# Four layers with float32r pairs: first chunk split between two engines, small transfers moved, second weight ahead of w3

**Trace summary.** The page is one execution under the profiler, slowest core; times in us unless marked ns, Lnnn a source line. Parts: engine busy times, 40 slices in busy tenths (PEclk is TensorE's granted clock), DMA queues, the critical chain, the costliest instruction groups (busy, mean ns, idle before and its releaser), DMA issues.

```text
span 97.5 us, 1676 instructions
## 1 busy us (share of the span) xinstructions
PE 92.5 (95%) x514; PEld 76.6 (79%) x514; DVE 68.0 (70%) x116; ACT 54.4 (56%) x100; POOL 53.9 (55%) x66
## 2 busy tenths in 40 slices
PE   3999999999999999999999999999999999999960
PEld 3757788889898898978888888888888888888830
DVE  2041699996499996999977876885877867714530
ACT  2353589990899506895565457448448447235200
POOL 5830600000695999949999695693892920915000
PEclk9999999999999999999999999999999999999998
DMA  1899999869999998943028839749551060110203
GB/s 45 233 286 292 386 390 297 253 226 286 337 330 357 371 372 269 316 168 111 12 108 230 321 126 235 304 150 312 200 185 44 3 217 15 55 52 0 86 22 108
DMA packets 8942, 19.78 MB, mean 203 GB/s; under 512 B 998, under 2 KB 2278, under 8 KB 8934
## 3 DMA queue, kind: packets, MB, share of 16 engines
q1 hardware_dynamic: 8688, 19.54, 59.6%
q0 software_dynamic: 96, 0.01, 0.6%
q10 hardware_dynamic: 150, 0.13, 0.4%
HBM read 17.58 MB, written 2.10 MB: 202 GB/s over the span
## 4 chain that ended last, share of the span: by engine, by line
PE 90%; DMA 4%; ACT 1%; DVEq 1%; POOL 0%; issue 0%; DVE 0%; POOLq 0%
PE bank L638 9%; PE bank L601 8%; PE bank L602 8%; PE bank L646 8%; PE bank L639 8%; PE bank L606 8%; PE bank L547 5%; PE bank L550 5%; PE bank L553 4%; PE bank L661 4%; PE bank L575 4%; PE bank L563 4%; DMA w_raw<-w0T_dram 4%; PE bank L565 4%; PE bank L564 4%; PE bank L616 4%
## 5 line engine op out<-in xcount | busy, mean ns | idle before, releaser
L408 DVE TENSOR_TENSOR x_lo<-x_raw,x_hi 128x512 fp32r<-128x512 f32 (+1 forms) x16 | 15.5, 984 | 9.8 <-ACT x_hi L287 7.7
L243 POOL TENSOR_TENSOR b_cat<-ab_raw,b_cat 32x512 fp32r<-32x512 f32 x8 | 12.8, 1604 | 14.4 <-ACT b_cat L318 14.4
L408 DVE TENSOR_TENSOR w_lo<-w_raw,w_hi 128x512 fp32r<-128x512 f32 (+1 forms) x16 | 15.7, 998 | 2.4 <-ACT w_hi L305 2.4
L249 POOL TENSOR_TENSOR w_raw<-w_raw,identity_halo 128x256 f32<-128x256 f32 x8 | 7.0, 883 | 13.4 <-DMA w_raw<-w1T_dram 13.4
L638 PE MATMUL bank<-w_hi,x2T_hi 128*128 128x512 f32 x32 | 13.6, 426 | 0.0
L639 PE MATMUL bank<-w_lo,x2T_hi 128*128 128x512 f32 x32 | 12.6, 393 | 0.0
L249 POOL TENSOR_TENSOR x_raw<-x_raw,identity_halo 128x256 f32<-128x256 f32 x8 | 11.5, 1452 | 1.2 <-DMA x_raw<-w1T_dram 1.2
L352 ACT CAST x2T_hi<-bank 128x512 fp32r<-128x512 f32 x8 | 4.7, 589 | 8.5 <-PE bank L616 8.5
L222 POOL TENSOR_TENSOR w_raw<-w_raw,identity_halo 128x128 f32<-128x128 f32 x8 | 6.2, 788 | 4.8 <-DMA w_raw<-w0T_dram 4.8
L646 PE MATMUL bank<-w_hi,x2T_lo 128*128 128x512 f32 x32 | 8.8, 395 | 0.0
L305 ACT CAST x_hi<-x_raw 128x1024 fp32r<-128x1024 f32 x8 | 8.4, 1054 | 0.5 <-POOL x_raw L249 0.5
(11 more groups left out here) (84 smaller groups left out, 227.5 us busy)
## 6 DMA issues: line engine op xcount, KB each, us to landing
w_raw<-w1T_dram SPq DMA_DIRECT2D x8, 512.0 KB, 6.2
x_raw<-w1T_dram SPq DMA_DIRECT2D x8, 512.0 KB, 5.2
ab_raw<-ab_dram SPq DMA_DIRECT2D x8, 288.5 KB, 4.3
out_dram<-w_raw SPq DMA_DIRECT2D x7, 256.0 KB, 2.0
w_raw<-ab_dram SPq DMA_DIRECT2D x6, 288.0 KB, 4.8
x_raw<-xT_dram SPq DMA_DIRECT2D x5, 256.0 KB, 7.6
w_raw<-w0T_dram SPq DMA_DIRECT2D x4, 256.0 KB, 6.1
w_raw<-w3T_dram SPq DMA_DIRECT2D x4, 256.0 KB, 5.6
```

The costliest lines, as they stand in the source:

```text
L243: nc.gpsimd.tensor_tensor(b_lo, ab3_raw[0:G, b % 2, B_COLS], b_lo.bitcast(F32), ALU.subtract).then_inc(b3_lo_ready, 1)
L249: nc.gpsimd.tensor_tensor(d, d, identity.unsqueeze(1).broadcast_to([P, 2, P]), ALU.add).then_inc(w1_plus_i, 1)
L408: return nc.vector.tensor_tensor(out_, full, hi.bitcast(F32), ALU.subtract)
```

**Timings so far.**

| | before |
|---|---|
| time, median of 3 | 99.31 us (99.3 to 99.72) |
| profiled execution, its time | 99.15 us |
| its span | 97.5 us |
| TensorE busy | 92.5 us (95%) |
| VectorE busy | 68.0 us (70%) |
| ScalarE busy | 54.4 us (56%) |
| GpSimd busy | 53.9 us (55%) |
| moved by DMA | 19.78 MB, mean 203 GB/s |
| chain that ended last | TensorE 90%, DMA 4% |

**Computes.**

```python
x = x + (x @ w0.T + bias0 + (x @ A0[id0].T) @ B0[id0].T)          # L0, low rank 16
x = x + x @ w1[id1].T                                              # L1, one 512x512 weight per batch
x = x + x * sigmoid(conv5(masked_sum(x, len) / len))[:, :, None]   # L2, a gate per token
x = x + (x @ w3.T + bias3 + scale[id3] * (x @ A3[id3].T) @ B3[id3].T)   # L3
```

**Patch.** Eight things are different:

- The warm-up is 28 products of 128 columns in place of 10 of 512, and the memset ahead of it is 96x128 in place of 96x512.
- The first x chunk is rounded on VectorE (`raise_x_first`). The first w0 chunk is rounded on ScalarE in two pieces, the 384 columns off the diagonal before GpSimd has added the identity; output columns 1, 2, 3 are multiplied first and 0 last.
- The three id transfers stand behind ScalarE's first table load; taps, lengths and bias0 stand behind GpSimd's four additions to w0.
- Chunks 2 and 3 of w0 come in one transfer, and the second group of x in two transfers in place of four.
- w1(1) goes into the place of the second x group, w1(2) into that of the first; w1(1) is loaded, added to and split ahead of w3.
- x1T of group one is split ahead of w1(0) on ScalarE and VectorE.
- The low-rank h of group two is split ahead of w3 on VectorE, behind it on ScalarE.
- lengths and the band are made later on VectorE, and the first two x1T chunks of group two are split ahead of the first row sum.

```diff
-WARM_UPS = 10
+WARM_UPS = 28
...
-        w1_raw = [w1_own[0], *(x[:, :, :, :].rearrange("p b c s -> p b (c s)") for x in x_raw), w0_raw]
+        w1_raw = [w1_own[0], *(x_raw[g][:, :, :, :].rearrange("p b c s -> p b (c s)") for g in (1, 0)), w0_raw]
...
                 if b == 1:
+                    sp.wait_ge(x_lo_ready, 2 * C)
+                if b == 2:
                     sp.wait_ge(a0_lo_ready, 5)
                     sp.wait_ge(b0_lo_ready, 5)
-                if b == 2:
-                    sp.wait_ge(x_lo_ready, 2 * C)
...
-            load_chunk(w0_raw, w0T, 2, w0_loaded)
-            load_chunk(w0_raw, w0T, 3, w0_loaded)
-            for j in range(GROUP):
-                sp.dma_start(x_raw[1][:, j, :, :].rearrange("p c s -> p (c s)"), xT[GROUP + j, :, :]).then_inc(x_batch_loaded[j], DMA)
+            sp.dma_start(half_of(w0_raw, 1), w0T[:, 2 * D:].rearrange("p (c n) -> p c n", c=2)).then_inc(w0_loaded[2], DMA)
+            for k in range(2):
+                sp.dma_start(x_raw[1][:, 2 * k:2 * k + 2, :, :].rearrange("p b c s -> p b (c s)"),
+                             xT[GROUP + 2 * k:GROUP + 2 * k + 2, :, :].rearrange("b p n -> p b n")).then_inc(x_pair_loaded[k], DMA)
...
             load_w1(0)
+            load_w1(1)
             sp.wait_ge(a0_lo_ready, 3)
             sp.wait_ge(b0_lo_ready, 3)
             for c in range(C):
                 load_chunk(w3_raw, w3T, c, w3_loaded)
-            load_w1(1)
...
+            pool.wait_ge(zero_ready, 1)
+            pool.wait_ge(identity_ready, 1)
+            for c in range(C):
+                add_identity(w0_raw, c, w0_loaded[min(c, 2)], w0_plus_i)
             pool.dma_start(conv_taps[:, :], conv_w.partition_broadcast(P)).then_inc(taps_and_lengths_loaded, DMA)
...
-            add_identity_w1(0)
-            for c in range(C):
-                add_identity(w3_raw, c, w3_loaded, w3_plus_i)
-            add_identity_w1(1)
+            for b in range(2):
+                add_identity_w1(b)
+            for c in range(C):
+                add_identity(w3_raw, c, w3_loaded[c], w3_plus_i)
...
+            def raise_w0_first():
+
+                act.wait_ge(w0_loaded[0], DMA)
+                nc.scalar.copy(w0_hi[:, 0, P:], w0_raw[:, 0, P:]).then_inc(w0_first_off_diagonal_ready, 1)
+                act.wait_ge(w0_plus_i, 1)
+                nc.scalar.copy(w0_hi[:, 0, 0:P], w0_raw[:, 0, 0:P]).then_inc(w0_hi_ready, 1)
...
+            act.wait_ge(zero_ready, 1)
+            nc.scalar.activation(gate[:, 0:1], zero[:, :], ACT.Sigmoid)
             for n, which in enumerate((id0, id1, id3)):
                 act.dma_start(ids[:, n, :], which[:, :]).then_inc(ids_loaded, DMA)
-            act.wait_ge(zero_ready, 1)
-            nc.scalar.activation(gate[:, 0:1], zero[:, :], ACT.Sigmoid)
-            for c in range(C):
+            raise_w0_first()
+            for c in range(1, C):
                 raise_w0(c)
                 raise_x(0, c)
...
             raise_h0(0)
-            for half in range(2):
-                raise_w1(0, half)
             for oc in range(C):
                 raise_x1T(0, oc)
+            for b in range(2):
+                for half in range(2):
+                    raise_w1(b, half)
             for c in range(C):
                 raise_w3(c)
-            raise_w1(1, 0)
             raise_h0(1)
-            raise_w1(1, 1)
             copy_x2(0)
...
+            def raise_x_first():
+                dve.wait_ge(x_first_loaded, DMA)
+                nc.vector.tensor_copy(by_batch(x_hi[0], 0), x_chunk(0, 0)).then_inc(x_first_hi_ready, 1)
...
-            nc.vector.memset(h0_cat[:, :].bitcast(F32), 0.0).then_inc(warm_up_ready, 1)
+            nc.vector.memset(h0_cat[:, 0:P].bitcast(F32), 0.0).then_inc(warm_up_ready, 1)
+            raise_x_first()
...
+            for half in range(2):
+                lower_w1(1, half)
+            lower_h0(1)
             for c in range(C):
                 lower_w3(c)
-            lower_w1(1, 0)
-            lower_h0(1)
-            lower_w1(1, 1)
+            for oc in range(2):
+                lower_x1T(1, oc)
             sum_x2(0)
-            for oc in range(C):
+            for oc in range(2, C):
                 lower_x1T(1, oc)
...
-                pe.wait_ge(x_hi_ready, c + 1)
-                pe.wait_ge(w0_hi_ready, c + 1)
-                for oc in range(C):
+                if c == 0:
+                    pe.wait_ge(x_first_hi_ready, 1)
+                    pe.wait_ge(w0_first_off_diagonal_ready, 1)
+                else:
+                    pe.wait_ge(x_hi_ready, c)
+                    pe.wait_ge(w0_hi_ready, c + 1)
+                for oc in (1, 2, 3, 0):
+                    if c == 0 and oc == 0:
+                        pe.wait_ge(w0_hi_ready, 1)
...
-                nc.tensor.matmul(bank[6][:, :], h0_cat[:, 0:P], h0_cat[:, :], start=True, stop=True)
+                nc.tensor.matmul(bank[6][:, 0:P], h0_cat[:, 0:P], h0_cat[:, 0:P], start=True, stop=True)
```

More of the change, by code:

```diff
@@ L88, in layers_kernel @@
         ps_x2T, ps_conv = bank[4], bank[5]
-        x_first_loaded, x_rest_loaded, x_batch_loaded = sem("x_first_loaded"), sem("x_rest_loaded"), sems("x_batch_loaded", GROUP)
-        w0_loaded, w3_loaded = sems("w0_loaded", C), sems("w3_loaded", C)
+        x_first_loaded, x_rest_loaded, x_pair_loaded = sem("x_first_loaded"), sem("x_rest_loaded"), sems("x_pair_loaded", 2)
+        w0_loaded, w3_loaded = sems("w0_loaded", C - 1), sems("w3_loaded", C)
         w1_loaded = [sems(f"w1_half_{k}_loaded", 4) for k in range(2)]
@@ L100, in layers_kernel @@
         length_ready, inv_length_ready, band_step = sem("length_ready"), sem("inv_length_ready"), sem("band_step")
+        x_first_hi_ready, w0_first_off_diagonal_ready = sem("x_first_hi_ready"), sem("w0_first_off_diagonal_ready")
         x_hi_ready, x_lo_ready = sem("x_hi_ready"), sem("x_lo_ready")
@@ L220, in add_identity @@
                 diagonal = w_raw[:, c, c * P:(c + 1) * P]
-                pool.wait_ge(loaded[c], DMA)
+                pool.wait_ge(loaded, DMA)
                 nc.gpsimd.tensor_tensor(diagonal, diagonal, identity, ALU.add).then_inc(done, 1)
@@ L259, in _ @@
                            allow_small_or_imprecise_dtypes=True).then_inc(position_ready, 1)
-            pool.wait_ge(zero_ready, 1)
-            pool.wait_ge(identity_ready, 1)
+            for b in range(2):
+                add_identity_w1(b)
             for c in range(C):
-                add_identity(w0_raw, c, w0_loaded, w0_plus_i)
-            add_identity_w1(0)
-            for c in range(C):
-                add_identity(w3_raw, c, w3_loaded, w3_plus_i)
-            add_identity_w1(1)
+                add_identity(w3_raw, c, w3_loaded[c], w3_plus_i)
             split_a3(0)
@@ L279, in raise_x @@
             def raise_x(g, c):
-                if g == 0 and c == 0:
-                    act.wait_ge(x_first_loaded, DMA)
                 if g == 0 and c == 1:
@@ L284, in raise_x @@
                 if g == 1 and c == 0:
-                    for j in range(GROUP):
-                        act.wait_ge(x_batch_loaded[j], DMA)
+                    for k in range(2):
+                        act.wait_ge(x_pair_loaded[k], DMA)
                 nc.scalar.copy(by_batch(x_hi[g], c), x_chunk(g, c)).then_inc(x_hi_ready, 1)
@@ L408, in subtract @@
                 return nc.vector.tensor_tensor(out_, full, hi.bitcast(F32), ALU.subtract)
+            def raise_x_first():
+                dve.wait_ge(x_first_loaded, DMA)
+                nc.vector.tensor_copy(by_batch(x_hi[0], 0), x_chunk(0, 0)).then_inc(x_first_hi_ready, 1)
             def lower_x(g, c):
-                dve.wait_ge(x_hi_ready, C * g + c + 1)
+                if g == 0 and c == 0:
+                    dve.wait_ge(x_first_hi_ready, 1)
+                else:
+                    dve.wait_ge(x_hi_ready, C * g + c)
                 subtract(by_batch(x_lo[g], c), x_chunk(g, c), by_batch(x_hi[g], c)).then_inc(x_lo_ready, 1)
@@ L491, in _ @@
                 lower_w0(c)
-            dve.wait_ge(taps_and_lengths_loaded, 2 * DMA)
-            nc.vector.tensor_copy(length[:, :], length_int[:, :]).then_inc(length_ready, 1)
             for c in range(C):
@@ L497, in _ @@
                 lower_a0(b)
[L498 to L501, removed]
             for b in range(GROUP):
@@ L507, in _ @@
                 lower_a0(b)
+            dve.wait_ge(taps_and_lengths_loaded, 2 * DMA)
+            nc.vector.tensor_copy(length[:, :], length_int[:, :]).then_inc(length_ready, 1)
             lower_h0(0)
+            dve.wait_ge(length_ready, 1)
+            nc.vector.reciprocal(inv_length[:, :], length[:, :]).then_inc(inv_length_ready, 1)
+            dve.wait_ge(identity_ready, 1)
+            make_band()
+            for oc in range(C):
+                lower_x1T(0, oc)
             for half in range(2):
                 lower_w1(0, half)
-            for oc in range(C):
-                lower_x1T(0, oc)
```

(10 more changed lines are left out.)

**Effect.** New time over old: 1.0373, so slower.

The changed kernel takes 103.05 us (median of 10 runs, 102.36 to 103.59) against 99.42 us before in the same job: a ratio of 1.0373, with a 95% interval of 1.0328 to 1.0418. It is 3.6 us slower by these medians, 3.7 by the ratio, and every one of its times lies above the predicted range of 96.6 to 99.4 us.

A forecast was written before the change was run, and what follows sets the result against it. TensorE was taken to bound the kernel, nearly all matmuls after the warm-up's memset wait. From 99.3 us, 1.9 us saved at the front and 0.4 us charged for reordering gave 97.8 us, range 96.6 to 99.4 us.

The forecast's parts named there:

- The reordering removes no wait, as there was none; it can add one: Middle: moving w1 and w3 saves TensorE nothing; w3's 2.48 us of remainders may delay the transposes at 41.99; charged 0.4 us.
- The sum: Whole kernel: 99.3 us before, less 1.9 us saved at the front, plus 0.4 us charged for reordering, giving 97.8 us.
- The clock rises before 9 us and chunk two starts with its data, 1.7 to 1.9 us saved: Front: gapless warm-up raises the clock early, chunk two starts at 9.94 not 11.64; 1.7 us saved, perhaps 0.2 more.
- the 0.5 us that were read: Front: chunk one's data can be ready some 0.5 us earlier, since x no longer queues behind w0 on ScalarE.
- the 0.2 us allowed for the small transfers: Front: perhaps 0.2 us more saved because small transfers no longer share the first microseconds.
- The strongest way to the slower side: Front: shorter warm-up ends too early, clock stays 1.2 GHz through chunk two; about 101.5 us; chance of slower 0.12.

**Why the prediction was wrong.**

The main cause of the 3.6 us is VectorE's new order in the middle of the kernel. The remainders of w1(0), 2.58 us, were put behind x1T (layer 0's result, as layer 1 needs it), and the slot they had left, in which x1T is not ready yet, went to the band (the convolution's taps as a matrix). Together with w1(1) and h, the narrow low-rank product, ahead of it this ends w3's remainders at 41.77 us in place of 35.86. x2 is copied into the place of the raw w3, so that copy, x1T behind it, and TensorE's first transposes all wait: 2.0 us of idle TensorE, and 1.6 us more because its granted clock fell to 0.50 behind the pause and products took 0.43 us in place of 0.23. These numbers are those of one pair of traces. With only the middle changed the kernel was 2.9% slower (1.6 to 4.2%): 101.5 and 101.6 us where the clock did not fall, 103.0 where it did. With x2 of the first batch in a place of its own, so that its copy no longer waits for w3's remainders, the wait shrank from 1.96 to 0.70 us, the clock stayed up, and the changed kernel took 101.22 us. With w1(0) put back ahead of x1T and the band into an earlier pause it came from 103.05 to 100.7 us, about the 100.5 us of the changed front alone; the band put back by itself changed nothing (103.01 us). How much w1(0)'s place alone is worth stays open: the one traced execution with it put back, in which a half of w1(0) came late, took 102.51 us and still waited 1.98 us.

- **"The reordering removes no wait, as there was none; it can add one" was right, its price of 0.4 us was not: in the traces it measured 3.6.** The sum counted w3's own 2.48 us of remainders moving behind h. It did not follow VectorE's queue from its start, where w1(0) behind x1T put all that follows 2.0 us later (the next item starts at 33.60 in place of 31.58), w1(1) took 2.5, h 0.7, and w3 itself 0.5 more than before. Nor did it read how little room there was. Before, w3's remainders ended 3.4 us ahead of the x2 copy (35.86 against 39.31); they came 5.9 us later. And the first x1T remainder was through at about 41.83 us (40.93 + 0.76 + 0.14, the last two as in the chain after) for transposes at 41.99: what the copy lost beyond its 3.4 us, 2.5 us (41.85 against 39.31), had only these 0.2 us to hide in and the 0.4 us gained because x1T now comes ahead of the row sum (1.21 us behind the copy in place of 1.62). That leaves the 2.0 us.
- **That a wait costs only its length was the second part of that error.** With the wait filled by eight unused products the kernel took about 1.1 us less (101.89 us), and the clock stayed at 1.00 in all four executions. In two of twelve executions the changed kernel kept its clock without help and took only some 0.5 us less than in the others, so the size of this part, 1.6 us in the trace, is less sure than its being there.
- **"The clock rises before 9 us and chunk two starts with its data, 1.7 to 1.9 us saved" was wrong.** The warm-up was read by its columns, which are fewer (28 x 128 against 10 x 512). It took 6.24 us against 4.64, since a small product with its weight load took 0.22 us. It ran 1.5 us past the moment when the first chunk's x was ready (5.85 us). The clock then rose near 10.4 us, and between 9.7 and 12.2 in other traces of the same front. By its first product of the second group (19.82 us) the changed kernel had gained nothing; with the old middle put back, the changed front cost 1.2 us (1.4%, 0.6 to 2.2%). What an early rise would bring was sized roughly right: in one trace with the old front (only the middle changed) the clock rose near 8.2 us, chunk two started at 9.94, and the second group 1.4 us earlier than in the trace before (18.28 against 19.65). Why it came early there is not shown, as the same warm-up had it near 11.3 us in the trace before; with the changed front no trace had it before 9 us.
- **The data was indeed ready earlier**: the first chunk's x at 5.85 us in place of 6.21, 0.36 of the 0.5 us that were read, and the second chunk's at 9.27 in place of 9.94, more than the 0.2 us allowed for the small transfers. Twenty warm-ups in place of 28, in a kernel with w3's remainders first, let the first chunk start at 6.05 us and took 101.1 us against 101.85; the intervals overlap, so how much of the front's loss is the warm-up stays open.
- **The strongest way to the slower side was named wrongly.** It was a warm-up that ends too early. The one here ended too late, and the larger loss sat 30 us further on.

The rival that a single misplaced item made the loss fell as well: with w3's remainders put ahead of h and w1(1), TensorE waited 0.78 us for h in place of 2.0 for the transposes, the clock still fell, and the kernel took 101.85 us.

**What to carry to other kernels.**

When an engine that is 70% busy is reordered, follow its whole queue through the stretch and note at each item by when the critical engine needs it: a share of busy time hides a 13 us stretch without a pause and a deadline with 0.2 us to spare. Put work whose inputs are ready into the slots in which the next item's are not; moving it behind that item turns the slot into delay for everything after. A place that is reused makes the end of its last reader a deadline: in a place of its own, x2 left a wait of 0.70 us in place of 1.96. Price a warm-up by the measured time of its products, not by their columns, and count a pause of TensorE as its length plus the slow products that may follow.

**What the runs showed of the hardware that was not expected.**

- Neither does a pause always bring the clock down, nor does its length decide. It fell behind a wait of 1.96 us in the changed kernel, and behind ones of 0.78 and 1.03 us with w3's remainders first, but not behind waits of 1.23 and 2.13 us when only the middle was changed: that trace has a granted clock of 1.00 throughout, and products of 0.23 us behind both waits. Executions of one kernel differ too: the changed kernel's mean granted clock is 0.977 to 0.983 in ten of twelve and 1.00 in two. What decides stays open here. The Trainium skill ("TensorE: Matmul & The Clock Gate", Part 1) lists two states, the lower for an idle engine and the higher for a busy one; the 0.43 and 0.23 us of the traces agree with two levels.
- The granted clock of the page shows this fall (0.65, then 0.50), but not the slow start: it reads 1.00 from 0 to 15 us, while products take 0.43 us until the clock rises, between 8.2 and 12.2 us. There the length of the products is what to read.
- GpSimd's 128 x 128 additions to w3 took 0.41 us each while VectorE worked on x1T out of PSUM, and 1.34 us beside a subtraction with both inputs in SBUF, in the changed kernel:

```profile
30.58 0.41 POOL L223 TENSOR_TENSOR w_raw<-w_raw,identity_halo 128x128 f32<-128x128 f32 x1 [0.27 <-DMA w_raw<-w3T_dram]
31.25 1.34 POOL L223 TENSOR_TENSOR w_raw<-w_raw,identity_halo 128x128 f32<-128x128 f32 x1 [0.26 <-DMA w_raw<-w3T_dram]
```

With the middle alone changed, all four fell beside such subtractions and took 7.17 us, which made h late behind them on ScalarE. The Trainium skill ("SBUF — State Buffer", "Who interferes with whom") says that a VectorE instruction with two SBUF inputs contends with a GpSimd one that reads SBUF, and that one with a single SBUF input, outside the modes that use two ports, does not; these rows agree.
